# Adding two pairs of key tiles on VectorE before TensorE sums them

## The edit

VectorE adds pair 0 into pair 1 and pair 4 into pair 5 in each of groups 0 to 2 (in its steps for key tiles 6 and 15, after three of the step's maxima), and pair 0 into pair 2 and pair 4 into pair 5 in the last group (steps 8 and 13). TensorE sums 6 pairs instead of 8 in groups 0 to 2, and 2 instead of 4 in the last group; some of the sums move to a later step.

```diff
--- before.py
+++ after.py
@@ -119,7 +119,7 @@
 HEADS = range(HG)
 
 LAST_PAIRS = (0, 2, 4, 5)
-LAST_PAIR_AT = {0: 4, 2: 8, 4: 12, 5: 16}
+LAST_PAIR_AT = {2: 12}
 FIRST_DIRECT = 2
 
 
@@ -140,13 +140,18 @@
 
 
 
-def sum_units(s):
-
-    return [(p, p % 2 == 1) for p in range(PAIRS)]
-
-
-
-SUMS_AT = {p: 2 * p + 4 for p in range(PAIRS)}
+
+MERGED = {1: 0, 5: 4}
+MERGE_AT = {6: 1, 15: 5}
+LAST_MERGED = {2: 0, 5: 4}
+LAST_MERGE_AT = {8: 2, 13: 5}
+
+SUMS_AT = {1: 8, 2: 8, 3: 10, 5: 16, 6: 16, 7: 18}
+
+
+def merges_before(s):
+
+    return len(MERGED) * s
 DEN_AT, RECIP_AT, NORM_AT = 3, 6, 10
 
 
@@ -292,7 +297,7 @@
 
         mx_full, mx_free, m16_done = sem("mx_full"), sem("mx_free"), sem("m16_done")
         s_full, exp_done, values_done, sums_done = sem("s_full"), sem("exp_done"), sem("values_done"), sem("sums_done")
-        pool_pairs = sem("pool_pairs")
+        pool_pairs, pairs_merged = sem("pool_pairs"), sem("pairs_merged")
         o_copied, den_copied, rec_done, norm_done = sem("o_copied"), sem("den_copied"), sem("rec_done"), sem("norm_done")
         den_spread, rec_stored, rec_loaded, den_turned, rec_spread, rec_turned = sem("den_spread"), sem("rec_stored"), sem("rec_loaded"), sem("den_turned"), sem("rec_spread"), sem("rec_turned")
 
@@ -721,12 +726,17 @@
 
             def key_sums(s, p, ends):
 
-                if p == 0 and s >= 1:
+                merged = LAST_MERGED if s == LAST else MERGED
+                first, last_one = min(SUMS_AT), max(SUMS_AT)
+                if s < LAST and p == first and s >= 1:
                     pe.wait_ge(den_copied, s)
-                pe.wait_ge(*pair_added(s, p, HG - 1))
+                if p in merged:
+                    pe.wait_ge(pairs_merged, merges_before(s) + list(merged).index(p) + 1)
+                else:
+                    pe.wait_ge(*pair_added(s, p, HG - 1))
                 for j in range(HG):
                     last = nc.tensor.matmul(den_ps[j * HD:(j + 1) * HD, :], ones[:, :], pair[pair_slot(s, p)][:, j, :],
-                                            start=(s < LAST and p == 0), stop=(s < LAST and (p, ends) == sum_units(s)[-1]))
+                                            start=(s < LAST and p == first), stop=(s < LAST and p == last_one))
                 if ends:
                     last.then_inc(sums_done, 1)
 
@@ -758,12 +768,13 @@
                         values_last(n)
                     elif n >= 0:
                         values(s, n)
-                for p in range(PAIRS):
+                for p in SUMS_AT:
                     if s < LAST and SUMS_AT[p] == kt:
                         key_sums(s, p, p % 2 == 1)
                     if s >= 1 and SUMS_AT[p] == NKT + kt:
                         key_sums(s - 1, p, p % 2 == 1)
-                    if s == LAST and p in LAST_PAIRS and LAST_PAIR_AT[p] == kt:
+                for p in LAST_PAIR_AT:
+                    if s == LAST and LAST_PAIR_AT[p] == kt:
                         key_sums(s, p, False)
 
             def proj(k, g):
@@ -1261,13 +1272,26 @@
                 return {4: [gate_wp, wp_upper, wp_lower], 5: [gate_bias, add_bias], 6: [w1_upper], 9: [w1_lower, lambda: split_a(0)],
                         14: [lambda: split_a(1)], 15: [lambda: split_a(2)]}
 
+            def merge(s, p):
+                merged = LAST_MERGED if s == LAST else MERGED
+                a, b = pair[pair_slot(s, merged[p])], pair[pair_slot(s, p)]
+                dve.wait_ge(*pair_added(s, p, HG - 1))
+                nc.vector.tensor_tensor(b[:, :, :], a[:, :, :], b[:, :, :], ALU.add).then_inc(pairs_merged, 1)
+
             late = late_work()
             for s in range(NG):
                 for kt in range(NKT):
                     if s + 1 < NG and kt == TURN_AT:
                         combine(s + 1)
                         negate(s + 1)
-                    for m in maxima_in_step(s, kt):
+                    todo = maxima_in_step(s, kt)
+                    for m in todo[:HG - 1]:
+                        maximum(*m)
+                    if s < LAST and kt in MERGE_AT:
+                        merge(s, MERGE_AT[kt])
+                    if s == LAST and kt in LAST_MERGE_AT:
+                        merge(s, LAST_MERGE_AT[kt])
+                    for m in todo[HG - 1:]:
                         maximum(*m)
                     if s >= 1:
                         if kt == RECIP_AT:

```

## The program it belongs to

```python
ssg = jax.nn.silu(c) @ ada_w + ada_b
msa_shift, msa_scale, msa_gate, mlp_shift, mlp_scale, mlp_gate = jnp.split(ssg, 6, axis=-1)
h = modulate(_layernorm(x, ln1_w, ln1_b), msa_shift, msa_scale)     # x: (2, 2048, 512)
q, k, v = jnp.split(h @ qkv_w + qkv_b, 3, axis=-1)                  # 16 heads x 32
scores = jnp.einsum('bhqd,bhkd->bhqk', q, k) / jnp.sqrt(jnp.float32(HD))
attn = jax.nn.softmax(scores, axis=-1)
a = jnp.einsum('bhqk,bhkd->bhqd', attn, v)
x = x + msa_gate[:, None, :] * (a @ proj_w + proj_b)
h = modulate(_layernorm(x, ln2_w, ln2_b), mlp_shift, mlp_scale)
x = x + mlp_gate[:, None, :] * (jax.nn.gelu(h @ fc1_w + fc1_b) @ fc2_w + fc2_b)
```

## Where the time went without the edit

| quantity | before |
|---|---|
| time, median of 3 runs | 504.15 us (500.62 to 559.51) |
| time of the profiled execution | 505.57 us |
| span of its slowest core | 503.8 us (cores 494.1 to 503.8) |
| PE busy | 469.0 us (93%) |
| DVE busy | 309.9 us (62%) |
| ACT busy | 217.2 us (43%) |
| POOL busy | 162.0 us (32%) |
| PE share of the chain that ended last | 71% |

### Its profile

One profiled execution on the slowest core, in us unless ns is written; L12 is line 12 of the kernel. 1 busy time (PEld: TensorE's weight loads), 2 busy tenths in 40 slices (PEclk: granted clock), 3 DMA queues, 4 the chain that ended last, 5 costly groups with the idle time before them and its releaser, 6 DMA issues.

```text
span 503.8 us, 6598 instructions; the slowest of 8 cores (494.1 to 503.8 us)
## 1 busy us (share of the span) xinstructions
PE 469.0 (93%) x2448; PEld 299.0 (59%) x2448; DVE 309.9 (62%) x532; ACT 217.2 (43%) x387; POOL 162.0 (32%) x140
## 2 busy tenths in 40 slices
PE   1689999899899999999999999999999978999997
PEld 1457788576678645544454444543443768888885
DVE  5517637658666787657766766663970677546433
ACT  2327222222112176556655665557785376131310
POOL 2000000000000067767666756777882000000000
PEclk9999999999899999999999999998999989999999
DMA  7917897997216382225045110006100980000002
GB/s 229 309 52 141 222 246 229 160 287 221 81 50 182 72 167 49 50 65 126 2 94 117 30 35 2 21 3 223 60 12 9 275 322 1 0 1 0 1 1 83
DMA packets 29175, 53.29 MB, mean 106 GB/s; under 512 B 3336, under 2 KB 3400, under 8 KB 29144
## 3 DMA queue, kind: packets, MB, share of 16 engines
q1 hardware_dynamic: 29144, 52.88, 39.5%
HBM read 40.93 MB, written 11.03 MB: 103 GB/s over the span
## 4 chain that ended last, share of the span: by engine, by line
PE 71%; DMA 11%; DVE 9%; issue 3%; ACT 3%; SPq 2%; POOL 0%; POOLq 0%; ACTq 0%; DVEq 0%
PE bank L718 12%; PE bank L709 11%; PE bank L576 10%; PE bank L618 9%; PE bank L862 9%; PE bank L848 8%; DMA k_dram<-st 5%; PE bank L728 5%; DMA x_in<-in_x 4%; DVE mpart L1116 3%; PE bank L664 2%; PE bank L738 1%; ACT prob L986 1%; SPq L400 1%; DMA ks<-k_dram 1%
## 5 line engine op out<-in xcount | busy, mean ns | idle before, releaser
L1116 DVE TENSOR_REDUCE mpart<-bank 128x1 f32<-128x512 f32 x256 | 160.3, 682 | 69.3 <-PE bank L576 68.9
L347 POOL TENSOR_TENSOR pair<-prob 128x512 f32<-128x512 f32 x112 | 150.0, 1369 | 100.4 <-ACT prob L986 100.3
L986 ACT ACTIVATE prob<-bank 128x512 f32<-128x512 f32 x256 | 132.8, 613 | 78.2 <-PE bank L709 76.6
L576 PE MATMUL bank<-ks,qs 96*128 96x512 f32 x256 | 108.1, 429 | 5.2 <-DMA ks<-k_dram 3.4
L709 PE MATMUL bank<-qs,ks 97*128 97x512 f32 x256 | 92.4, 408 | 1.6 <-ACT prob L986 1.1
L576 PEld LDWEIGHTS bank<-ks,qs 96*128 96x128 f32 x256 | 47.8, 188 | 52.3 <-issue 21.1
L718 PE MATMUL bank<-prob,vs 128*32 128x512 f32 x512 | 63.8, 611 | 0.0
L709 PEld LDWEIGHTS bank<-qs,ks 97*128 97x128 f32 x256 | 47.6, 189 | 23.2 <-ACT prob L986 12.7
L522 POOL TENSOR_TENSOR rstd<-var_eps,minus_half 128x1 f32<-128x1 f32 x20 | 11.2, 560 | 145.5 <-DVE var_eps L1066 145.5
L961 ACT ACTIVATE st<-bank,qkv_b 128x512 fp32r<-128x512 f32 x20 | 13.6, 687 | 45.3 <-PE bank L618 35.1
L718 PEld LDWEIGHTS bank<-prob,vs 128*32 128x32 f32 x512 | 13.9, 110 | 29.9 <-issue 17.0
(11 more groups left out here) (137 smaller groups left out, 627.2 us busy)
## 6 DMA issues: line engine op xcount, KB each, us to landing
ks<-k_dram SPq DMA_DIRECT2D x45, 256.0 KB, 5.8
w_raw<-in_fc_w SPq DMA_DIRECT2D x8, 1024.0 KB, 12.1
k_dram<-st SPq DMA_DIRECT2D x15, 512.0 KB, 6.7
ada<-in_ada_w SPq DMA_DIRECT2D x6, 1024.0 KB, 16.0
x_in<-in_x SPq DMA_DIRECT2D x8, 512.0 KB, 12.8
qs<-q_dram SPq DMA_DIRECT2D x12, 256.0 KB, 9.9
q_dram<-st SPq DMA_DIRECT2D x4, 512.0 KB, 8.9
wk_raw<-in_qkv_w SPq DMA_DIRECT2D x2, 512.0 KB, 10.6
```

Source lines behind the costliest of these rows:

```text
L347: engine.tensor_tensor(pair[pair_slot(s, p)][:, j, :], prob[2 * p % RING][:, j, :], prob[(2 * p + 1) % RING][:, j, :], ALU.add).then_inc(p ...
L576: nc.tensor.matmul(mx_ps[n % NBANK][:, :], qs[s % 3][0:STACK, j, q * P:(q + 1) * P], ks[s % 2][0:STACK, j, c * CH:(c + 1) * CH], start=Tru ...
L986: nc.scalar.activation(prob[kt % RING][:, j, :], score_bank(HG * n + j)[:, :], ACT.Exp, scale=SCALE).then_inc(exp_done, 1)
L1116: nc.vector.tensor_reduce(mpart[:, jq, c:c + 1], mx_ps[n % NBANK][:, :], AX_X, ALU.max).then_inc(mx_free, 1)
```

## Expected

TensorE and VectorE were taken to alternate in the touched steps. Additions cost 8.5 to 13.5 us, removed sums save 7.8, so 0.7 to 5.7 us slower; taken as +2.5 us, 506.5 us, range 500 to 511 us.

## Measured

Change in run time: +1.7%.

The kernel takes 510.67 us (median of 4 executions, 508.88 to 512.62), the kernel before on the same chips 502.95 us (median of 4: 500.62, 501.75, 504.15 and 559.51). The ratio is 1.017 with a 95% interval of 1.010 to 1.024, so it is slower by 5 to 12 us, about 8.5. The profiled execution took 509.46 us, its slowest core 507.7 us (501.1 to 507.7 over the cores).

The account below looks back on a forecast made before the run.

Parts of the forecast that it names:

- What is removed: On TensorE's path: 8 key sums go, two in each group, at 0.98 us each, at most 7.8 us.
- Key tile 6: VectorE's addition falls in idle time, 1.0 us left, and overruns by 1.3 to 2.3 us, three times: 3.9 to 6.9 us.
- Key tile 15: Groups 0 and 1: addition among 11 gapless VectorE maxima, the whole 2.3 to 3.3 us lost, twice: 4.6 to 6.6 us.
- GpSimd: VectorE's additions take 2.28 us with GpSimd done, 3.26 us beside its adds, which stretch too, four taking 9.62 us.
- The last group: Additions in the last group have no maxima to hold up, so nothing is lost.
- The stated way to the other side: Three banks and longer two-sum steps hide the additions, GpSimd's adds hardly disturbed; 6 of 7.8 us remain, 498 us.

## Review

### Why the kernel got slower, and where the prediction missed

**The main cause.** In key tile 15 of groups 0 and 1 VectorE is the engine that sets the pace: it reduces 11 maxima without a gap while TensorE waits for its three banks. An addition of 2.3 to 3.2 us put there stops TensorE for 2.2 to 3.1 us. After that TensorE's granted clock is 0.50, the lower of its two levels, for part of the next 5 to 7 us, over the value products and key sums. With these additions left out and TensorE summing their pairs itself, the rest of the change kept, the kernel took 501.34 us, as before (ratio 1.000, 0.998 to 1.002), and the granted clock was 1.00 there on all eight cores; with them it took 510.67. With a VectorE reduction of 2.27 us in their place, which left GpSimd's adds at their length, it took 508.02 us. Each of the two stretches from one group's turned maxima to the next grew by 3.8 us where the slow clock was short, 2.2 of waiting and about 1.6 of slow clock, and by up to 5.3 us where it was long.

**What is removed: mis-sized, a little.** The prediction took 0.98 us for a key sum, at most 7.8 us for eight. In a step pair without a sum TensorE came from the value products to the next score in 1.85 us (191.56 to 193.41), with one, in the kernel before, in 2.72 us (323.10 to 325.82), so one sum is worth 0.87 us, and eight 7.0 us.

**Key tile 6: right, at the low end.** It foresaw that an addition in key tile 6 overruns VectorE's idle time by 1.3 to 2.3 us in each of three groups. It was 1.29 us: TensorE waited 0.86 us, and its clock stayed at 1.00. Together with three sums removed ahead of it, the first stretch got 1.4 us shorter (3 x 0.87 less 1.29 is 1.3).

**Key tile 15: right in mechanism, wrong in size, and this is the step that failed.** The step said that "the whole 2.3 to 3.3 us is lost, twice, 4.6 to 6.6 us". The addition was indeed wholly lost. But the term had nothing for TensorE's clock. Without the late addition, but with the sum that it saves, a middle stretch would take 57.5 us (the 58.38 measured with the addition left out, less 0.87). The first took 61.36, so the late addition cost 3.8 us, not 2.3: 2.17 of waiting and 1.7 of slow clock. The second cost 4.7 us on the median core and over 6 us on the three cores where the slow clock was long. That is 8.5 to 10 us for the term instead of 4.6 to 6.6. With the other terms as measured (3.9 added in key tile 6, 0.3 in the last group, 7.0 removed) the sum is 5.7 to 7.2 us, where the prediction's own sum ended at 5.7. The clock's part is 3.3 us on a median core and up to 4.9, and of the distance from the forecast +2.5 us to the measured 8.5 (5 to 12) it is the largest piece. The time is that of the slowest of eight cores, and 1 to 3 us of it are not traced to a stretch here, though they lie within the interval.

**GpSimd: seen, and small.** The addition took 3.2 us at the second place and 3.0 in group 2's key tile 15 instead of 2.28. At the first place it took 2.28, but there four GpSimd adds took 7.1 us instead of 5.0. The Trainium skill, "SBUF — State Buffer", section "SBUF: two separate sides", tells of a port pair that the two engines lock for a whole instruction, on VectorE's side when it has two SBUF inputs. The trace agrees: the addition stretched GpSimd's adds, the reduction with one input did not (4.97 us for four). Its price: at the first place the reduction and the addition made the same stretch once the extra sum is allowed for (62.2 us on the cores where the slow clock was short, against 61.36 + 0.87); at the second the addition was 1 us dearer (62.14 against 62.26 + 0.87).

**The last group: nearly right.** Nothing was to be lost. The stretch has two sums less and one more that moved into it, 0.87 us to gain; it gained 0.6, and 0.87 when the late addition of group 2, which runs into it beside GpSimd's adds, was left out.

**The stated way to the other side** (the three banks absorb the additions, 498 us) was wrong at key tile 15 and half right at key tile 6, where an addition of 2.5 us cost 1.29.

**What was not the cause.** Moving sums so that two stand in one step cost nothing: it was kept in the kernel of 501.34 us. Nor is it the additions as work: with the late one moved into the 2.1 us in which VectorE idles between combining and turning the maxima, the two stretches were 57.85 and 57.9 us, 0.1 us under the kernel before, and the clock was 1.00. Two executions of that kernel took 499.86 and 499.39 us, too few to call it faster. Nor does the clock need one long wait of TensorE: with the reduction cut into four, and TensorE's waits of 0.45 to 0.70 us in place of one of 2.15, the clock still fell to its lower level and the kernel took 508.50 us.

### What to carry to other kernels

Before handing work to an engine with 38% of its time free, look at the stretch where the work will stand: an engine with no gap between its instructions there is the bottleneck there, and the whole duration is paid. If it is TensorE that waits, add the clock: here 2.2 us of waiting cost another 1.6 us, and more on some cores. And the same work in a place where its engine already waits for another one, 2.1 us here, cost almost nothing.

### What was not expected of the hardware

- After TensorE's work was thinned, by one wait of 2.15 us or by up to three of 0.45 to 0.70 us, the granted clock was 0.50 to 0.71 in the next windows of 2 to 3 us, and 1.00 again by the next scores. One wait of 0.86 us in key tile 6 left it at 1.00 on all eight cores, while on one core it fell after one of 0.45 us in key tile 15: the length of a single wait does not decide it in these runs.
- The time at the lower level differed between cores of one execution, in two steps: over 20 us it took away 1.8 us on some and 3.4 us on others, and the same stretch took 62.2 or 63.5 to 63.8 us.
- Cutting an addition of 2.28 us into four by head made it 4.1 to 4.8 us beside GpSimd's adds (1.80, 1.15, 1.15, 0.68 on one core), while a reduction with one input, cut in the same way, went from 2.27 to 2.7 us. What orders the pieces and GpSimd's adds was not tried.
